# A vision-transformer tower: attention rows by a matmul with a selection matrix of 68 columns in place of a 128-column transposition, image sums by one matmul each

**Profiler page.** How to read it: one execution, slowest core, us unless ns; L and a number is a source line. 1 busy time by engine, 2 the same in 40 slices (tenths; PEclk the granted TensorE clock), 3 DMA queues, 4 the chain that set the end, 5 groups by cost and what they waited for, 6 DMA issues and landing times.

```text
span 4160.2 us, 118697 instructions
## 1 busy us (share of the span) xinstructions
PE 3979.1 (96%) x37256; PEld 2933.9 (71%) x37256; DVE 2844.3 (68%) x8798; ACT 2490.4 (60%) x6081; POOL 2117.6 (51%) x2759
## 2 busy tenths in 40 slices
PE   6999999999999999999999999999999999999986
PEld 4677777777777777777777777777777777777763
DVE  3676676677676776776776776776766766766762
ACT  1466666666666566566566666666666666666654
POOL 3454554554554555555555555555555555555532
PEclk8999999999999999999999999999999999999997
DMA  3445445545545545545544544554554554454431
GB/s 100 85 78 90 84 74 90 86 72 90 88 71 89 83 79 87 81 82 85 82 83 82 83 85 79 83 87 79 81 89 80 79 88 83 77 89 84 75 53 27
DMA packets 384896, 337.45 MB, mean 81 GB/s; under 512 B 51792, under 2 KB 376528, under 8 KB 376528
## 3 DMA queue, kind: packets, MB, share of 16 engines
q1 hardware_dynamic: 384848, 336.83, 49.3%
HBM read 81.23 MB, written 19.37 MB: 24 GB/s over the span
## 4 chain that ended last, share of the span: by engine, by line
PE 70%; DVE 9%; ACT 9%; issue 7%; POOL 3%; SPq 1%; DVEq 0%; DMA 0%; ACTq 0%; POOLq 0%
PE work L1030 12%; PE av_bank L944 11%; PE work L929 9%; PE mx_bank L893 9%; PE work L988 8%; PE work L999 7%; PE work L955 5%; ACT probs L511 3%; PE work L975 3%; DVE maxes L653 3%; PE work L1132 2%; PE work L1010 2%; ACT xn L553 2%; POOL rstd L400 2%; DVE bst L709 1%
## 5 line engine op out<-in xcount | busy, mean ns | idle before, releaser
L653 DVE TENSOR_REDUCE maxes<-mx_bank 128x2 f32<-128x394 f32 (+1 forms) x3072 | 1635.6, 559 | 653.2 <-PE mx_bank L893 640.2
L511 ACT ACTIVATE probs<-work 128x394 f32<-128x394 f32 (+1 forms) x3072 | 1333.8, 499 | 436.7 <-PE work L929 427.2
L893 PE MATMUL mx_bank<-stack_k,stack_q 96*128 96x197 bf16 (+1 forms) x6144 | 1020.8, 253 | 48.3 <-DVE maxes L653 19.7
L929 PE MATMUL work<-stack_q,stack_k 99*128 99x197 bf16 (+1 forms) x6144 | 959.8, 252 | 24.9 <-ACT probs L511 19.4
L383 POOL TENSOR_TENSOR parts<-rest,ones 128x394 bf16<-128x394 f32 x384 | 323.5, 842 | 967.8 <-DVE rest L696 967.8
L893 PEld LDWEIGHTS mx_bank<-stack_k,stack_q 96*128 96x128 bf16 (+1 forms) x6144 | 545.0, 107 | 303.6 <-DVE maxes L653 162.1
L929 PEld LDWEIGHTS work<-stack_q,stack_k 99*128 99x128 bf16 (+1 forms) x6144 | 524.6, 105 | 273.7 <-ACT probs L511 183.6
L944 PE MATMUL av_bank<-probs,val 128*32 128x197 f32 x12288 | 660.9, 336 | 9.6 <-ACT probs L511 1.3
L1030 PE MATMUL work<-const,xin 128*128 128x192 f32 (+1 forms) x3072 | 543.8, 327 | 0.7 <-DVE down_b L643 0.7
L1030 PEld LDWEIGHTS work<-const,xin 128*128 128x128 f32 (+1 forms) x3072 | 455.7, 166 | 27.8 <-DVE down_b L643 1.2
L944 PEld LDWEIGHTS av_bank<-probs,val 128*32 128x32 f32 x12288 | 321.8, 109 | 201.9 <-ACT probs L511 70.4
(11 more groups left out here) (120 smaller groups left out, 5879.0 us busy)
## 6 DMA issues: line engine op xcount, KB each, us to landing
xin<-x_dram SPq DMA_DIRECT2D x64, 1182.0 KB, 5.2
stack_q<-parts SPq DMA_DIRECT2D x768, 98.5 KB, 3.6
stack_k<-parts SPq DMA_DIRECT2D x768, 98.5 KB, 5.0
stack_q<-parts SPq DMA_DIRECT2D x768, 49.2 KB, 4.4
stack_k<-parts SPq DMA_DIRECT2D x768, 49.2 KB, 2.4
out_dram<-res SPq DMA_DIRECT2D x64, 192.0 KB
out_dram<-res SPq DMA_DIRECT2D x64, 103.5 KB
const<-const_dram SPq DMA_DIRECT2D x1, 3683.0 KB, 11.7
```

Source lines behind the costliest of these rows:

```text
L511: nc.scalar.activation(probs[0:ROWS[T], q % 2, T, 2 * hp:2 * hp + 2, :], sc_bank[step % len(RING)][0:ROWS[T], 0:2 * S].rearrange("p (h s) ...
L653: nc.vector.tensor_reduce(maxes[0:ROWS[T], 2 * b + T, h:h + 2], mx_bank[step % 2][0:ROWS[T], 0:2 * S].rearrange("p (h s) -> p h s", h=2), ...
L893: last = nc.tensor.matmul(mx_bank[step % 2][0:ROWS[T], h * S:(h + 1) * S], part(stack_q[s], KS, h0 + h, b, COLS[T]), part(stack_k[s], KS, ...
L929: last = nc.tensor.matmul(sc_bank[step % len(RING)][0:ROWS[T], h * S:(h + 1) * S], part(stack_k[s], KM, h0 + h, b, COLS[T]), part(stack_q[ ...
```

**Timings so far.**

| | before |
|---|---|
| median of 3 runs | 4167.65 us |
| profiled execution, its own time | 4162.02 us |
| its span | 4160.2 us |
| PE (TensorE matmul) busy | 3979.1 us (96%) |
| PEld (weight load) busy | 2933.9 us (71%) |
| DVE (VectorE) busy | 2844.3 us (68%) |
| ACT (ScalarE) busy | 2490.4 us (60%) |
| POOL (GpSimd) busy | 2117.6 us (51%) |
| granted TensorE clock, mean | 0.987 |
| chain that ended last | PE 70%, DVE 9%, ACT 9%, issue 7%, POOL 3% |

**Computes.**

```python
tokens = einsum('npi,di->npd', patches, W_map) + b_map      # 196 patches of 768
tokens = concatenate([cls, tokens], axis=1) + positional    # S = 197, D = 192
mean = jnp.mean(tokens, axis=(-2, -1), keepdims=True)       # over the whole image
var = jnp.var(tokens, axis=(-2, -1), keepdims=True)
x = (tokens - mean) / jnp.sqrt(var + LN_EPS) * ln_w + ln_b
att = softmax(q k^T / 4)                                    # q, k, v: per head 16x16
h = tokens + att v

a = softmax(q k^T / 4) v                                    # q, k, v of layernorm(h)
h = h + (a @ w_proj + b_proj)

pred = relu(layernorm(h) @ W1.T + b1) @ W2.T + b2
out = h + layernorm(pred @ Wo.T + bo) * gamma + beta
```

**Modification.**

`attention_rows` used the tile of `attT` as stationary weights and the identity of 128 columns as the moving operand, in transposition mode. It now uses the same weights and a matrix `pick` of 68 columns in an ordinary f32 matmul; 64 columns pick the 16 values of four heads, and 4 pick one of the 16 equal sum rows for each head. `normalise` reads the packed layout. `image_sum` was two accumulating matmuls of 2 columns each (one for each row tile); it is now one matmul with 4 columns over all 128 rows, and VectorE adds the two tiles. Rows above 69 of the second tile hold zeros for that, so the deviations are taken by two operations.

```diff
+PICK = 4 * DH + 4
...
         def sums(T):
-            return work[k][0:ROWS[T], :].rearrange("p (b t h d) -> p t b h d", b=IMGS, t=2, h=4)[:, T]
+            return work[k][0:ROWS[T], 0:NT * PICK].rearrange("p (b t c) -> p t b c", b=IMGS, t=2)[:, T]
...
-            nc.vector.reciprocal(rden[0:R, T::2, heads], sums(T)[:, :, :, DH]).then_inc(rden_done[s], 1)
+            nc.vector.reciprocal(rden[0:R, T::2, heads], sums(T)[:, :, 4 * DH:PICK]).then_inc(rden_done[s], 1)
...
-                sums(T)[:, :, :, 0:DH],
+                sums(T)[:, :, 0:4 * DH].rearrange("p b (h d) -> p b h d", h=4),
...
     if step == 8:
-        nc.vector.tensor_copy(mean_img[:], work[k][:, 0:IMGS])
-        nc.vector.tensor_tensor(dev_img[:], mv_img[:, :, :, 0],
-                                work[k][:, 0:IMGS].unsqueeze(1).broadcast_to((P, 2, IMGS)),
-                                ALU.subtract).then_inc(read[k], 1)
+        nc.vector.tensor_reduce(mean_img[:], work[k][:, 0:2 * IMGS].rearrange("p (t b) -> p b t", t=2),
+                                AX.X, ALU.add).then_inc(read[k], 1)
+        dve.wait_ge(read[k], count)
+        for T, R in enumerate(ROWS):
+            nc.vector.tensor_tensor(dev_img[0:R, T, :], mv_img[0:R, T, :, 0], mean_img[0:R, :],
+                                    ALU.subtract).then_inc(dev_done, 1)
...
     if step == 15:
-        nc.vector.tensor_scalar(var_img[:], work[k][:, 0:IMGS], LN_EPS, None,
-                                ALU.add).then_inc(read[k], 1)
+        nc.vector.tensor_reduce(var_sum[:], work[k][:, 0:2 * IMGS].rearrange("p (t b) -> p b t", t=2),
+                                AX.X, ALU.add).then_inc(read[k], 1)
+        dve.wait_ge(read[k], count)
+        nc.vector.tensor_scalar(var_img[:], var_sum[:], LN_EPS, None, ALU.add).then_inc(varimg_done, 1)
...
     def attention_rows(B, s, four, number):
...
-            last = nc.tensor.transpose(ps[0:R, n * P:(n + 1) * P], attT[:, four, b, COLS[T]], ident)
+            last = nc.tensor.matmul(ps[0:R, n * PICK:(n + 1) * PICK], attT[:, four, b, COLS[T]], pick,
+                                    start=True, stop=True)
...
     def image_sum(B, name, rhs):
         k, ps = begin(B, name)
-        for T in range(2):
-            last = nc.tensor.matmul(ps[:, 0:IMGS], avg[0:ROWS[T], :], rhs(T),
-                                    start=T == 0, stop=T == 1)
-        last.then_inc(full[k], 1)
+        nc.tensor.matmul(ps[:, 0:2 * IMGS], avg, rhs, start=True, stop=True).then_inc(full[k], 1)
...
+    pick = np.zeros((P, PICK), f32)
+    for h in range(4):
+        pick[2 * DH * h:2 * DH * h + DH, DH * h:DH * (h + 1)] = np.eye(DH, dtype=f32)
+        pick[2 * DH * h + DH, 4 * DH + h] = 1.0
+    put("pick", pick)
```

**Predicted.** The prediction took TensorE to bound the kernel: +50 us for attention rows, -25 for image sums and +2 for VectorE make +27, some +24 after partial hiding, so 4192 us, range 4174 to 4218 us.

**Outcome.** Run time went up by 2.2%.

The changed kernel takes 4259.58 us (median of 4 runs, 4257.69 to 4260.93) against 4167.16 us for the kernel before in the same comparison (4 runs). The ratio is 1.0221, 95% interval 1.0203 to 1.0238: 92 us slower. The direction was forecast, the size was not: 4192 us was expected and 4218 us was the upper end of the range.

A forecast was written before the change was run, and what follows sets the result against it.

The forecast's parts named there:

- TensorE bounds the kernel, and the change reaches the end nearly whole: Whole kernel: TensorE is busy 96% of the span, with 70% of the last chain, so both edits reach the end nearly whole.
- No fifth of it: Whole kernel: about a fifth of the added time may vanish in TensorE's waits, turning +27 us into some +24 us.
- An ordinary f32 matmul is two instructions with two loads: Attention rows: an ordinary f32 matmul is two instructions, each with its own weight load; 0.17 us with 128 stationary columns.
- The price of a block: Attention rows: four matmuls take 0.57 us instead of 0.44 us, 0.13 us more in each of 384 blocks, +50 us.
- The image sums, forecast as -25 us on TensorE: Image sums: two of four instructions remain, each set by its load; 0.195 us saved, 128 times, -25 us.
- +2 us for VectorE: VectorE: three more small operations a unit, but busy only 68%; +2 us where the row maxima wait for it.
- The other side that it named: Attention rows: all weight loads hidden, block 0.46 us, only 8 us added against 25 saved, 4151 us; faster had chance 0.07.

**Why the direction was right and the size wrong.**

**The main cause.** The transposition of a tile is one instruction, the ordinary f32 matmul that replaced it is two, and each of the two loads the weights anew. Going over to the ordinary matmul with the same 128-column identity cost 183 us. Cutting the moving columns from 128 to 68 gave back 83 of these (with the new rows alone the kernel took 4263.8 us, 100 us over the kernel before). It could give back no more because the load of 128 f32 weight columns then sets the pace (the eight loads of a block follow each other for 0.70 us): with 69 weight columns in every tile, all else on TensorE the same, and the output rows above 69 of the full tiles left out, the kernel took 4191.7 us, 28 us over the kernel before. So 72 of the 100 us are time of weight loads that a stream of 68 columns is too short to hide.

**TensorE bounds the kernel, and the change reaches the end nearly whole: right.** A block of four tiles grew by about 0.25 us, which is 96 us for 384 blocks, and the new rows alone cost 100 us. No fifth of it vanished in waits, as the forecast had allowed for.

**An ordinary f32 matmul is two instructions with two loads: right.** The trace after has 3072 of them where 1536 transpositions stood.

**The price of a block, forecast as 0.57 us against 0.44 us: this step failed.** It was measured as 0.67 us (and 0.84 for 0.59, 0.75 for 0.49 us in the two other blocks of a core). The forecast took the 0.17 us of a pair of matmuls with 128 weight columns and 64 moving columns from the value projection of the kernel before. There, each such pair follows a stream of 128 columns, which takes about 0.11 us and hides the load of the pair's first instruction; only the second load lay bare. Inside the new block every stream in front of a load has 68 columns, so both loads lie bare. The same timeline had the missing half: after a pair of 64-column streams, the next 128-column pair with 128 weight columns took 0.28 us to its successor (2010.57 to 2010.85), and 0.23 us with 69 weight columns (2010.23 to 2010.46). By the runs, an instruction with 69 weight columns takes 0.50 / 8 = 0.0625 us in such a block, and one with 128 weight columns (0.67 - 4 x 0.0625) / 4 = 0.105 us on average. From the starts of the loads, which include the first one whole, it is (0.70 - 4 x 0.0625) / 4 = 0.11 us. The image sums of the kernel before, four instructions with 128 weight columns and next to no stream, had shown 0.097 us each; four times that and four times the 0.0575 us that the forecast had for an instruction with 69 weight columns is 0.62 us, much nearer.

A rule bears on this. The Trainium skill, "TensorE: Matmul & The Clock Gate", section "LDWEIGHTS (loading the stationary operand)", gives a load as the number of weight columns divided by 1.2, in ns, whatever the rows of contraction: 107 ns for 128 columns and 57.5 ns for 69. The runs agree within some 5 ns (0.105 to 0.11 us, and 0.0625 us, an instruction). By that rule the block is an estimated 4 x 0.107 + 4 x 0.0575 = 0.66 us, against 0.67 measured.

**The image sums, forecast as -25 us on TensorE: right there (-29 us), but not at the end.** The forecast counted +2 us for VectorE because VectorE is busy only 68% of the span. But in the stage of the image sums TensorE waits for VectorE's row maxima. Two small operations there took 0.13 us from the start of the first to the start of the next row maximum; the reduction, the wait for its result and two subtractions take 0.46 us. With one matmul for each sum but VectorE's old operations the kernel took 4137.4 us, 26 us faster than the kernel before; with VectorE's new operations 4160.6 us, 3 us faster. The chain on VectorE cost 23 us where 2 were counted. The 23 us are shown for the additions of mean and variance together. That most of it is the mean's chain is read from the timelines: from the mean's sum to the variance's TensorE took 4.77 us with the new operations and 4.44 us with the old ones, and the 0.33 us between, in 64 units, are 21 us.

**The sum.** 96 for the rows, -29 for the sums and +23 for VectorE make 90 us, against 92 measured. The forecast had 50, -25 and 2; that the direction came out right did not hang on luck, as the rows outweighed the sums even at the forecast's price. The other side that it named, all loads hidden and 4151 us, missed by more: even with 69 weight columns a block takes 0.50 us, not 0.46.

**What to carry to other kernels.**

Before a transposition is replaced by a matmul with fewer columns, count instructions and loads, not columns: price each instruction at the longer of its weight load and the stream in front of it, and take a row of the trace only if the same length of stream stands in front of the load. A pair's time behind a long stream hides one of its loads. An engine that is busy 68% on average can still be the one waited for in a stage: here a short dependent chain on it, 0.33 us longer in each unit, took back 23 of the 26 us that the bounding engine had saved with its two shorter sums.

**What the runs showed of the hardware that was not expected.**

With tiles of 64 and 69 weight columns in turn, a block of eight f32 instructions took 0.97 us, and with 69 columns throughout 0.50 us; in the whole kernel that is 4362.0 against 4191.7 us, or 170 us / 384 = 0.44 us a block. The traces say that the change between groups of widths costs this, and not the width of 64. The third block of a core shows it, with what stands in front of it. First with 64 and 69 columns in turn, then with 69 throughout:

```profile
2038.08 0.36 PE L969 MATMUL work<-minus_ident,max_parts 128*36 128x128 bf16 x4
2038.28 1.11 PE L961 MATMUL work<-const,attT 128*64 128x68 f32 x8
2039.22 0.44 PE L1017 MATMUL work<-const,xT1A 128*128 128x128 f32 x2
```

```profile
2024.55 0.36 PE L969 MATMUL work<-minus_ident,max_parts 128*36 128x128 bf16 x4
2024.84 0.71 PE L961 MATMUL work<-const,attT 128*69 128x68 f32 x8
2025.39 0.44 PE L1017 MATMUL work<-const,xT1A 128*128 128x128 f32 x2
```

Behind instructions with 36 weight columns, 64 columns begin after 0.20 us and 69 columns after 0.29 us; behind instructions with 128 weight columns it is the other way round, 0.28 us for 64 and 0.18 us for 69. So 36 and 64 columns are of one group here, and 69 and 128 of another. Within a block of 64 and 69 in turn there are three changes of group. At its start the first block of a core gains a fourth, and the third block loses the one between 36 and 69; the second, behind instructions with 32 columns, gains none if 32 is a group of its own. From the start of the work in front to the start of the work behind, the blocks take 0.57, 0.42 (2035.21 to 2038.08 against 2022.10 to 2024.55) and 0.30 us more than with 69 throughout. That is 0.14, 0.14 and 0.15 us for each of four, three and two changes, and 1.29 us in 128 cores is 165 of the 170 us.

The Trainium skill, "TensorEngine Tiling (Array Packing)", section "Key Properties", says that changing the tiling mode, unlike changing the tile, drains TensorE. That fits, but no trace here shows a drain as such, and no run has 64 columns in all tiles. Nor does it show everywhere: in a group of transpositions of the kernel before (`xw_xl`, L975), the step from 128 to 64 weight columns takes 0.06 us from start to start (2011.66 to 2011.72), no more than the same step between two instructions with 128 (2011.48 to 2011.55).
